# Fusing the tables, the norm and the first projection, and the first merge with the second projection, in a graph network

**Profiler page.** The page is one execution under the profiler, slowest core; times in us unless marked ns, Lnnn a source line. Parts: engine busy times, 40 slices in busy tenths (PEclk is TensorE's granted clock), DMA queues, the critical chain, the costliest instruction groups (busy, mean ns, idle before and its releaser), DMA issues. The chain is left out here.

```text
span 3656.4 us, 57467 instructions
## 1 busy us (share of the span) xinstructions
PE 2623.6 (72%) x12416; PEld 2110.0 (58%) x12417; DVE 2145.1 (59%) x5019; ACT 1204.5 (33%) x2753; POOL 1675.8 (46%) x1709
## 2 busy tenths in 40 slices
PE   0468888874487878853899085888888835499994
PEld 0256666653365666643899043666666624499993
DVE  2467776765477766766322745888888866611113
ACT  0133333321233433321133015565556411033331
POOL 0077777750377777710354006777777500022220
PEclk9966777777777777775799587888888866599997
DMA  2166666630366656504466427777877502255555
GB/s 54 42 160 155 157 161 156 156 99 17 108 155 157 153 154 158 147 23 150 140 211 200 89 70 207 228 227 223 230 226 222 172 3 108 80 168 187 179 181 153
DMA packets 211660, 536.40 MB, mean 147 GB/s; under 512 B 61559, under 2 KB 102108, under 8 KB 203411
## 3 DMA queue, kind: packets, MB, share of 16 engines
q0 software_dynamic: 96192, 284.94, 30.0%
q1 hardware_dynamic: 115027, 250.08, 21.8%
q10 hardware_dynamic: 384, 0.76, 0.1%
HBM read 495.45 MB, written 40.19 MB: 146 GB/s over the span
## 5 line engine op out<-in xcount | busy, mean ns | idle before, releaser
L611 POOL DMA_INDIRECT e_rowbuf<-row_tab,e_idx x1440 | 1432.7, 995 | 957.7 <-DMA e_gates<-gate_tab 490.6
L128 PE MATMUL e_p_z<-e_rowbuf,e_hot 125*126 125x264 f32 (+2 forms) x2880 | 927.4, 478 | 23.0 <-DVE e_rowbuf L877 17.0
L128 PEld LDWEIGHTS e_p_z<-e_rowbuf,e_hot 125*126 125x126 f32 x2880 | 645.2, 234 | 176.9 <-issue 41.2
L128 PE MATMUL e_p_q<-z,e_codet 125*125 x960 | 318.8, 494 | 75.7 <-issue 58.2
L683 ACT ACTIVATE e_zb<-e_p_z 30x264 f32<-30x264 f32 (+1 forms) x480 | 175.0, 379 | 524.1 <-PE e_p_z L128 521.0
L1382 ACT ACTIVATE x_ht<-x_p_h,x_pack 128x128 f32<-128x128 f32 x704 | 201.3, 369 | 438.4 <-PE x_p_h L128 438.4
L128 PEld LDWEIGHTS x_p_h<-x_xt,x_pack 128*128 128x128 f32 x2816 | 337.7, 194 | 6.0
L128 PE MATMUL x_p_h<-x_xt,x_pack 128*128 128x128 f32 x2816 | 338.1, 277 | 0.0
L128 PE MATMUL x_p_y<-x_w,x_ht 128*128 x1408 | 323.4, 379 | 0.0
L128 PEld LDWEIGHTS e_p_q<-z,e_codet 125*125 125x125 f32 x960 | 228.1, 248 | 137.2 <-issue 89.5
L128 PEld LDWEIGHTS e_p_q<-dwin,e_codet 125*125 125x125 f32 x1920 | 261.3, 219 | 77.2 <-issue 73.8
(11 more groups left out here) (281 smaller groups left out, 3066.9 us busy)
## 6 DMA issues: line engine op xcount, KB each, us to landing
e_codet<-code_tab SPq DMA_DIRECT2D x144, 610.4 KB
x_pack<-in_pack SPq DMA_DIRECT2D x56, 1030.0 KB, 5.2
x_pack<-in_pack SPq DMA_DIRECT2D x64, 516.0 KB, 3.6
e_rowbuf<-row_tab,e_idx POOLq DMA_INDIRECT x1440, 5.4
x_got<-y_tab SPq DMA_DIRECT2D x20, 560.0 KB
x_w<-in_w SPq DMA_DIRECT2D x16, 512.0 KB, 9.5
x_w<-in_w SPq DMA_DIRECT2D x8, 1024.0 KB, 12.7
row_tab<-kv SPq DMA_DIRECT2D x26, 250.0 KB
```

The source lines that it names most:

```text
L128: return nc.tensor.matmul(*args, **kw)
L611: g.indirect_dma_start(out=rowbuf[k][:, q, 0:ATT[l]["ROW"]], out_offset=None, in_=row_tab[l], in_offset=bass.IndirectOffsetOnAxis(ap=idx[k ...
```

**Starting point.**

| | us |
|---|---|
| median of 3 runs (3640.1 to 3650.29) | 3640.46 |
| profiled execution | 3658.15 |
| its span | 3656.4 |

**Task.**

```python
def gat_layer(h, W, a_src, a_dst, src, dst, concat):
    hp = (h @ W.T).reshape(n, nh, nf)
    e = (hp[src] * a_src).sum(-1) + (hp[dst] * a_dst).sum(-1)
    e = jnp.where(e > 0, e, NEG_SLOPE * e)
    e_max = jax.ops.segment_max(e, dst, num_segments=n)
    ex = jnp.exp(e - e_max[dst])
    e_sum = jax.ops.segment_sum(ex, dst, num_segments=n)
    alpha = ex / (e_sum[dst] + 1e-16)
    out = jax.ops.segment_sum(hp[src] * alpha[..., None], dst, num_segments=n)
    return out.reshape(n, nh * nf) if concat else out.mean(axis=1)
...
h = jax.nn.relu(gat_layer(x, W1, a1_src, a1_dst, src, dst, True))    # 4 heads
return gat_layer(h, W2, a2_src, a2_dst, src, dst, False)             # 1 head
...
x = x + _L0_gnn_ref(_layernorm(x, axis=-1), edge_index, ...)
x = x + _L0_ffn_ref(_layernorm(x, axis=-1)[None], ...)[0]
x = x + _L1_gnn_ref(_layernorm(x, axis=-1), src, dst, ...)
x = x + _L1_ffn_ref(_layernorm(x, axis=-1)[None], ...)[0]
```

**Patch.** The norm and the first projection move into the block that makes the tables; x is loaded in five pieces, VectorE takes the statistics of each piece, and ScalarE applies the norm (as scale and bias), evicts the transposes and the products. The first merge hands each sum of five windows straight to the second projection, and the clamp at zero becomes the function by which ScalarE evicts the transposes. The weights are loaded at the start of these blocks from ScalarE's queue. Rows are stored five windows at a time, in 112 and 13 rows, and 25 windows instead of 26. `split_rows` and the norm's helpers only move, the latter with a range of windows.

```diff
+        def gat_rows(l, ph, p_tr, p_o, s_src, evict):
...
+            tr = [sb(f"{name}tr{k}", [128, KC, 128], F32, ph) for k in range(2)]
+            rows = sb(name + "rows", [W, NW, RW], F32, ph)
...
+            def load(act):
+                act.dma_start(wnat[:], t[f"W{l}"].rearrange("(c p) i -> p c i", p=128)).then_inc(s_wld, 16)
+                act.dma_start(wts[:, :, 0:D], t[f"WT{l}"].rearrange("(c p) o -> p c o", p=128)).then_inc(s_wld, 16)
+                act.wait_ge(s_am, 1)
...
+                        act.dma_start(amat[o % 128:o % 128 + m, o // 128, k * H + h:k * H + h + 1],
+                                      t[f"a{l}_{nm}"][o:o + m, :]).then_inc(s_wld, 16)
...
+            def turn(pe, j):
+                pe.wait_ge(s_src, j + 1)
+                if j > 0:
+                    pe.wait_ge(s_feat, j)
+                for c in range(KC):
+                    last = nc.tensor.transpose(p_tr[:, c * 128:c * 128 + W], z[:, j, c * 128:(c + 1) * 128],
+                                               ident[0:W, 0:W])
+                last.then_inc(s_turn, 1)
+
+            def product(pe, j):
+                if j == 0:
+                    pe.wait_ge(s_wts, 1)
+                pe.wait_ge(s_feat, j + 1)
+                if j >= 2:
+                    pe.wait_ge(s_emit, j - 1)
+                for c in range(KC):
+                    last = mm(p_o[j % 2][0:W, 0:RW], tr[j % 2][:, c, 0:W], wts[:, c, :], start=c == 0, stop=c == KC - 1)
+                last.then_inc(s_prod, 1)
+
+            def features(act, j):
+                act.wait_ge(s_turn, j + 1)
+                if j >= 2:
+                    act.wait_ge(s_prod, j - 1)
+                a.activation(tr[j % 2][:, :, 0:W],
+                             p_tr[:, 0:256].rearrange("p (c w) -> p c w", c=KC)[:, :, 0:W], evict).then_inc(s_feat, 1)
+
+            def emit(act, j):
+                act.wait_ge(s_prod, j + 1)
+                a.activation(rows[:, j, :], p_o[j % 2][0:W, 0:RW], ACT.Copy).then_inc(s_emit, 1)
...
+            def store(sp, c):
+                sp.wait_ge(s_emit, 5 * c + 5)
+                split_rows(sp, lambda lo, hi: table[lo:hi, 5 * c:5 * c + 5, :],
+                           lambda lo, hi: rows[lo:hi, 5 * c:5 * c + 5, 0:D + H], s_row)
...
-                sp.dma_start(xcur[:, 0:NW, :], t["x"].rearrange("(w p) d -> p w d", p=W)).then_inc(s_in, 16)
+                for c in range(NW // 5):
+                    split_rows(sp, lambda lo, hi: xcur[lo:hi, 5 * c:5 * c + 5, :],
+                               lambda lo, hi: x_rows[lo:hi, 5 * c:5 * c + 5, :], s_x[c])
                 sp.wait_ge(s_rows, 1)
...
                 sp.wait_ge(s_cols, 1)
                 sp.dma_start(srcs_tab.rearrange("n p g -> p n g"),
                              srcp[:].rearrange("p (n g) -> p n g", g=G)).then_inc(s_out, 16)
+                for c in range(NW // 5):
+                    store(sp, c)
...
+                columns(pe)
+                turn(pe, 0)
+                for j in range(NW):
+                    if j + 1 < NW:
+                        turn(pe, j + 1)
+                    product(pe, j)
+                    if j == 17:
+                        turn_tables(pe)
...
+                act.wait_ge(s_shift, 1)
+                normal(0)
+                normal(1)
+                features(act, 0)
+                for j in range(NW):
+                    if j + 2 < NW:
+                        normal(j + 2)
+                    if j + 1 < NW:
+                        features(act, j + 1)
+                    emit(act, j)
...
-                dve.wait_ge(s_in, 48)
+                dve.wait_ge(s_in, 32)
...
+                columns_kept(dve)
+                for c in range(NW // 5):
+                    dve.wait_ge(s_x[c], 32)
+                    for w in range(5 * c, 5 * c + 5):
+                        v.bn_stats(stats[:, w, :], xcur[:, w, :])
+                norm_moments(dve, s_var, s_std, 0, NW)
+                vd(v.tensor_tensor(shift[:], mean[:, 0:NW], rstd[:, 0:NW], ALU.mult))
+                v.tensor_scalar(shift[:], shift[:], -1.0, None, ALU.mult).then_inc(s_shift, 1)
                 dve.wait_ge(s_er, 16 * PC * S)
...
         def merge(l, acc, scale, finish=None):
...
+                    if l == 0:
+                        features(act, 0)
+                        for j in range(NW):
+                            if j + 1 < NW:
+                                features(act, j + 1)
+                            emit(act, j)
...
-                        finish(c, part)
+                        if l == 0:
+                            v.tensor_tensor(z[:, c:c + 5, :], part[0][:], part[1][:], ALU.add).then_inc(s_sum, 5)
+                            if c == 0:
+                                columns_kept(dve)
+                        else:
+                            finish(c, part)
                         v.drain()
...
-                    project(f"p{l}_", z, RW,
-                            [(wnat[:], t[f"W{l}"].rearrange("(c p) i -> p c i", p=128)),
-                             (wts[:, :, 0:D], t[f"WT{l}"].rearrange("(c p) o -> p c o", p=128))], wts, emit,
-                            norm=l == 0, dve_first=dve_first, pe_first=pe_first, rows=rows, row_dram=row_tab[l])
```

More of the change, by code:

```diff
@@ L97, in build @@
         srcs_tab = nc.dram_tensor("srcs_tab", (NB, 128, G), I32).ap()
-        row_tab = [nc.dram_tensor(f"row_tab{l}", (NV * W, ATT[l]["ROW"]), F32).ap() for l in range(3)]
+        row_tab = [nc.dram_tensor(f"row_tab{l}", (N if l < 2 else NV * W, ATT[l]["ROW"]), F32).ap() for l in range(3)]
         head_tab = [nc.dram_tensor(f"head_tab{l}", (NGRP, D + 2 * ATT[l]["H"]), F32).ap() for l in range(3)]
@@ L141, in over, with norm_stats, window_stats, norm_moments @@
                 step(n, n % K, n // K)
+        def norm_stats(dve, src, s_var, s_std):
+            with dve.Fori(0, 2) as i:
+                for w in range(NV // 2):
+                    window_stats(src, i * (NV // 2) + w)
+            norm_moments(dve, s_var, s_std)
+        def window_stats(src, w):
+            v.bn_stats(stats[:, bass.ds(w, 1), :].rearrange("p a b -> p (a b)"),
+                       src[:, bass.ds(w, 1), :].rearrange("p a b -> p (a b)"))
+        def norm_moments(dve, s_var, s_std, lo=0, hi=NV, turn=1):
+            at = slice(lo, hi)
+            v.drain()
+            v.tensor_tensor(mean[:, at], stats[:, at, 1], stats[:, at, 4], ALU.add)
+            v.tensor_tensor(lt[0][:, at], stats[:, at, 1], stats[:, at, 4], ALU.subtract)
+            vd(v.tensor_tensor(lt[1][:, at], stats[:, at, 2], stats[:, at, 5], ALU.add))
+            v.tensor_scalar(mean[:, at], mean[:, at], 0.5, None, ALU.mult)
+            vd(v.tensor_scalar(lt[2][:, at], lt[0][:, at], 0.25, None, ALU.mult))
+            vd(v.tensor_tensor(lt[0][:, at], lt[0][:, at], lt[2][:, at], ALU.mult))
+            vd(v.tensor_scalar(lt[1][:, at], lt[1][:, at], 1.0 / D, EPS, ALU.mult, ALU.add))
+            v.tensor_tensor(lt[0][:, at], lt[0][:, at], lt[1][:, at], ALU.add)
+            v.drain().then_inc(s_var, 1)
+            dve.wait_ge(s_std, turn)
+            vd(v.reciprocal(rstd[:, at], lt[2][:, at]))
@@ new lines, in norm_apply @@
+        def norm_apply(dve, src, dst):
+            with dve.Fori(0, 2) as i:
+                for k in range(NV // 2):
+                    w = i * (NV // 2) + k
+                    v.tensor_scalar(dst[:, bass.ds(w, 1), :].rearrange("p a b -> p (a b)"),
+                                    src[:, bass.ds(w, 1), :].rearrange("p a b -> p (a b)"),
+                                    mean[:, bass.ds(w, 1)], rstd[:, bass.ds(w, 1)],
+                                    ALU.subtract, ALU.mult)
+            v.drain()
@@ new lines, in norm_sqrt, with split_rows, clear, columns @@
+        def norm_sqrt(act, s_var, s_std, lo=0, hi=NV, turn=1):
+            act.wait_ge(s_var, turn)
+            a.activation(lt[2][:, lo:hi], lt[0][:, lo:hi], ACT.Sqrt).then_inc(s_std, 1)
+        def split_rows(sp, out_of, in_of, signal):
+            for lo, hi in ((0, 112), (112, W)):
+                sp.dma_start(out_of(lo, hi), in_of(lo, hi)).then_inc(signal, 16)
+        def gat_rows(l, ph, p_tr, p_o, s_src, evict):
+            H, RW = ATT[l]["H"], D + 2 * ATT[l]["H"]
+            name = f"r{l}_"
+            wnat = sb(name + "wnat", [128, KC, D], F32, ph)
+            wts = sb(name + "wts", [128, KC, RW], F32, ph)
+            amat = sb(name + "amat", [128, KC, 2 * H], F32, ph)
+            tr = [sb(f"{name}tr{k}", [128, KC, 128], F32, ph) for k in range(2)]
+            rows = sb(name + "rows", [W, NW, RW], F32, ph)
+            s_am, s_wld, s_pa, s_wts, s_turn, s_feat, s_prod, s_emit, s_row = [
+                sem(name + n) for n in ("am", "wld", "pa", "wts", "turn", "feat", "prod", "emit", "row")]
+            table = row_tab[l].rearrange("(w p) d -> p w d", p=W)
+            def clear(dve):
+                v.memset(amat[:], 0.0).then_inc(s_am, 1)
```

(119 more changed lines are left out.)

**Predicted.** The prediction took serial order and transfers, not TensorE work, to bound both places changed. Minus 85 us in the first block and minus 45 us in merge and second projection made minus 130 us: 3510 us, range 3490 to 3532.

**After the run.** Change in run time: -4.0%.

The changed kernel takes 3499.36 us (median of 4 runs, 3497.0 to 3501.39); the kernel before takes 3645.38 us (median of 4). The ratio is 0.9596, with a 95% interval of 0.9578 to 0.9615: 146 us less, where 130 were forecast.

What follows compares the result with a forecast made beforehand.

Steps and rivals of the forecast that it cites:

- 130 were forecast: Whole kernel: minus 85 us in the first block and minus 45 us in merge and second projection, summing to minus 130 us.
- Waiting for x: Start of first block: endpoints no longer wait for x, so the table chain starts near 4 us; before, VectorE waited 28.3 us.
- The stores' pace: Both projections before the change: they run at the pace of one-window stores, 53.29 us for 26 and 51.49 us.
- the pace of TensorE: Second projection: TensorE sets the pace from 861 us, 25 windows at 1.55 us each, 42 us with the low clock.
- the second fusion was forecast at 45 us: Merge and second projection: ends at 909 where the last store was issued at about 950, minus 45 us after exits.
- The 3 us for the low clock: Second projection: 3 us more at the low clock, within the 42 us for 25 windows.
- The end of the first block: First block: row stores wait behind the column table until about 68 us, land near 88; edge stage starts at 93.
- The norm: First block: x, loaded in pieces, should be normalised near 32 us.
- the table transposes: First block: some 5 us of table transposes between the 25 windows, reaching 77 us.
- The 170 GB/s: First block's row stores: guessed rate at which 3.25 MB take 19 us.
- 85 were forecast: First block: edge stage begins at 93 in place of 178, minus 85 us.
- The rival named: Either stage: ScalarE and TensorE handshakes take 4 us a window, late stores queue, adding 60 us, 3640 us; slower 0.01.

**Why the prediction was right, and where its sizes were off.**

The main cause of the 146 us is order. The kernel before did one thing after another in blocks that each waited for their last transfer: all of x, then the tables, then the projection's weights, then the norm, then the projection; and later the merge, again weights, again a projection. The changed kernel runs these steps beside one another. Two other causes can be taken off. Wide stores (five windows, in 112 and 13 rows, from one buffer), put alone into the kernel before, gave 37.9 us, and the new shape of the load of x brings x 11.2 us earlier (at 19.05 us in place of 30.24). About 97 us remain for order, by subtraction; small items that no run took apart, as one window less and evictions on ScalarE, are in it. Two parts of it were run: all of x waited for again cost 15.4 us, and the second projection put after the whole merge again cost 19.8 us. The rest of it is read from the two traces alone. A large piece there is the 24.5 us from the tables' end (70.0 us) to the norm's start (94.5 us), which went to the last table's store, the end of the block and the weights; in the changed kernel the weights are in use at 13.73 us, while VectorE counts tiles.

- Waiting for x. The prediction said that the endpoints would let the table chain start near 4 us. It started at 3.93 us in place of 30.24. With all of x waited for again, the changed kernel took 15.4 us more, and its first edge stage (the gathers behind the first projection) began 15.2 us later; the other 11.2 us of that wait went with the load's new shape, which brought x at 19.05 us.
- The shape of the transfers. The load of x kept the transfer engines at a share of 0.34 and 121 GB/s before, and at 1.11 and 254 GB/s after (the share adds up the times of packets, so above 1 they overlap). These are stretches of the kernel before, of the changed kernel, and of the changed kernel with stores of one window in 125 rows; the columns are the stretch, its length, the busy time of PE, PEld, DVE, ACT and POOL, the granted clock, the DMA share and GB/s:

```profile
4.00:16.00 12.00, 0.00 (x0) 0.00 (x0) 0.00 (x0) 0.00 (x0) 0.00 (x0) 1.00 0.34 121
...
126.00:166.00 40.00, 24.60 (x112) 15.37 (x111) 13.31 (x56) 7.26 (x19) 0.00 (x0) 1.00 0.20 61
```

```profile
4.00:16.00 12.00, 3.62 (x12) 2.88 (x12) 8.58 (x29) 1.28 (x1) 0.00 (x0) 1.00 1.11 254
72.00:81.00 9.00, 0.00 (x0) 0.00 (x0) 0.00 (x0) 0.00 (x0) 0.00 (x0) 0.52 1.04 308
```

```profile
76.00:96.00 20.00, 0.00 (x0) 0.00 (x0) 0.00 (x0) 0.00 (x0) 0.00 (x0) 0.50 0.34 105
```

  The rows from 4 to 16 us are loads of x (in the changed kernel weights are loaded beside it), the others are row stores; those of the kernel before also waited for buffers. One load of 3.2 MB and stores of 0.13 MB each, one behind the other, show the same share of 0.34 as long as they have 125 rows, so neither the size of a transfer nor how many follow one another explains it. In both rows of the changed kernel 112 and 13 rows go apart. Stores of five windows in 125 rows were not run. The Trainium skill, page "DMA: Bandwidth & Descriptors", section "Why a DMA increments its semaphore by 16 and not by 1", says that a transfer is spread over the largest number of engines up to 16 that divides the slowest dimension of both sides. By that rule, as an estimate, a load of 125 rows could keep 5 of 16 engines busy, 0.31, and one of 112 rows all 16; the trace agrees with its 0.34, and with 1.11 after.
- The stores' pace. The prediction took 53.29 and 51.49 us of stores for what bounds the two projections, and that held: wide stores alone moved the first edge stage by 21.6 us and shortened the stretch from the merge's load to the second edge stage by 20.6. It did not say whether the pace was the store's or the wait for one of two buffers. With one-window stores in the changed kernel, where no buffer is waited for, the time was 29.7 us longer, 22 of it in the first block: at 105 GB/s the larger part is the store.
- The step that failed is the pace of TensorE: 1.55 us a window, got by adding the busy time of the products (28.7 us) to that of the transposes (11.7 us) and dividing by 26 windows. In the second projection the changed kernel shows 27.1 and 10.3 us busy in the same two groups, 37.4 us, within 30.2 us from the first transpose (764.03) to the start of the last eviction (794.23). Counting each moment once, TensorE was busy 29.6 of these. A window took 1.21 us with the slow first ones (granted clock 0.50, the lower level, from 764 to 767 us, and 1.00 from 770), and 1.09 between the product rows at 787.93, 789.02 and 790.11 us. So the busy times of successive matmuls overlap in this trace, and two groups of them cannot be added up to a time. The Trainium skill, page "Perfetto Trace Analysis", in the note ahead of its first section, calls matmul busy time a bad metric for judging how close a kernel is to roofline, because matmuls are pipelined; the 37.4 us in 30.2 agree. This term made 42 us of the second projection's 30, which is most of why the second fusion was forecast at 45 us and gave 58. The 3 us for the low clock in it came out: 30.2 us less 25 times 1.09 leaves about 3, though filling the pipeline is in it too.
- The end of the first block. The prediction let the row stores wait behind the column table (`srcs_tab`, the edges' source rows) until about 68 us, gave them 19 us and the block's end 5 us, and had the edge stage begin at 93 (these terms make 92). It began at 85.45 us. The stores were issued from 61.56 us, 6.4 us earlier, and that is most of the gain over the forecast. Only part of it is the pace: the column table's transposes stand behind the 18th window, and 18 windows took 26.6 us (29.34 to 55.91) where 1.6 us each make 28.8. The norm was ready at 28.7 us in place of 32, and the table transposes took 2.6 us (55.91 to 58.52) in place of 5.
- Luck in the same block. From the first store to the edge stage 24 us were forecast and 23.9 measured, but not by the steps that were forecast. The 170 GB/s were a guess that no row gave. In the changed kernel the column table, 0.24 MB in runs of 40 bytes, took 12.4 us to land from 61.09 us; meanwhile the transfer engines showed a share of 1.33 and moved 41 GB/s:

```profile
62.00:67.00 5.00, 4.78 (x25) 3.32 (x23) 0.00 (x0) 3.45 (x10) 0.00 (x0) 1.00 1.33 41
```

  Most bytes of the row stores moved only then, at 308 GB/s, until about 81.8 us, and the edge stage began 3.6 us later. Twelve us behind small packets and eight at nearly double the guessed rate came close to the 19 us by chance. With three of the five stores moved ahead of the column table the edge stage began 5.4 us earlier, so the queue did hold them.
- By the traces the first block gave 92.8 us where 85 were forecast and the second place 58.1 where 45 were: 21 us more than the forecast 130, of which the medians show 16. Both errors lay on the same side.
- The rival named, handshakes of 4 us a window, did not occur: windows took 1.31 us in the first projection (product rows at 39.30 and 41.92 us are two windows apart) and 1.09 in the second. Its 60 us in each of two stages would have given 3630 us, not 3640.
- The second fusion's 58 us come apart by the runs and rows: with its overlap taken away the kernel was 18.2 us longer in this stretch; the stores' pace gave 20.6 us where it was changed alone; the weights' load between the two blocks, gone from the path, had lasted from 882.66 (the last clamp's end) to 893.80 us, 11.1 us; the clamp, now a function in the eviction, had lasted 0.83 us for each five windows, 4.2 us for all. These make 54; the rest was not taken apart. With this fusion undone alone the kernel took 3553.28 us, 53.9 us more.

**What to carry to other kernels.**

Where blocks end with all engines and transfers done, look first at what each block's first instruction really needs, and start that part alone; here a wait of 26 us for 3.2 MB that the tables did not read, and 11 us around weights that could have been loaded any time before, were worth more than the clamp's 4 us. Transfers whose first dimension is 125 are worth splitting into 112 and 13, in loads (121 to 254 GB/s) and stores (105 to 308 GB/s) alike. For the pace of a pipelined engine take the distance between two starts in a stretch where it does not wait, not a sum of busy times.

**What was not expected of the hardware.**

One-window stores of 125 rows were expected to stream once no buffer was waited for, or else to keep their old pace; they did neither. They followed one another, but at 105 GB/s and a DMA share of 0.34, the share of the one load of x in 125 rows, and twenty-five of them needed 22 us more than ten stores of the same bytes in 112 and 13 rows. And a store of 0.24 MB in runs of 40 bytes took 12.4 us, longer than the 3.25 MB of rows behind it, most of which moved in the 9 us from 72 to 81. That is, by the trace, why the ten row stores of the first block held the edge stage until 85.45 us, 8.5 us after the last one's issue, against 6.0 us (795.47 to 801.47) in the second, where they came one by one: from the last packets, at about 81.8 and 798.1 us, the edge stage began 3.6 and 3.4 us later.
